# A selective-scan and sign-weight MLP kernel on eight cores: half of the partial sums added on POOL ahead of the transposes, and the first tile of x normalized from one load

## The edit

A step's four slots of sums are two pairs. A new POOL instruction per step, `add_halves`, adds the second pair into the first (128x1024 f32), and `z_trans` then transposes dx and two slots: 12 matmuls for 20. The pieces of the end of a step stand 0.5 to 1.5 positions later. Tile 0 gets its own normalization, `first_ln`: its 512 rows of x are loaded once, whole, into the not yet used activation buffer `hid`; ACT squares and DVE sums; the normalized values are transposed through two PSUM areas in turn and evicted by DVE; the projections run after each row block and B and C are stored once. The constants load on ACT's queue and POOL casts the two projection weights. B and C of tile 0 come back in six broadcasts, the first two of two rows each, where there were four of eight rows. The MLP units begin at position 0 where they began at -12. Left out below: the small operations of the statistics, which move without change but for a wait on DVE's sums, the code of tile 0 in `plan_ln`, semaphores, and waits that keep `hid`, `f_t` and the PSUM banks until tile 0's new pieces are done with them.

```diff
--- before.py
+++ after.py
@@ -32,7 +32,7 @@
 LB = 4
 NWR = 4
 NLD = 3
-P0 = -12
+P0 = 0
 GAP0 = 2.7
 GAP = (NPOS + 12 - P0 - UPT * GAP0) / (NU - UPT)
 
...
@@ -163,31 +164,42 @@
             return tk[name, i] if i >= 0 else None
 
 
-        tk["wx0"] = dma(ld[:, 0:2048], wx_d[:, 0:2048], s_cst)
-        dma(ld[:, 2048:2560], wx_d[:, 2048:2560], s_cst)
...
+        hidf = hid[:, :].bitcast(F32)
+        wx_f, wdt_f = hidf[:, 0:2560], hidf[:, 2560:4608]
+
+        def x0(ts):
+            return hidf[:, 8192 + ts * 2048:8192 + (ts + 1) * 2048]
+
+        for ts in range(4):
+            tk["x0", ts] = dma(x0(ts), x_d[ts * 128:(ts + 1) * 128, :], s_x0[ts])
+
+        def const(to, of):
+            return done(ACT.dma_start(to, of), s_cst, 16)
+
+        const(idb[:, :], idb_d[:, :])
...
+        const(wx_f, wx_d[:, :])
+        const(wdt_f, wdt_d[:, :])
...
+        tk["cst"] = const(idf[:, :], idf_d[:, :])
...
+        def make_constants():
+            need(POOL, tk["cst"])
+            tk["wx"] = done(POOL.tensor_copy(wx_sb[:, :], wx_f), s_pool)
+            tk["wdt"] = done(POOL.tensor_copy(wdt_sb[:, :], wdt_f), s_pool)
+            t = done(ACT.activation(negA[:, :], negA[:, :], AF.Exp), s_act)
+            need(ACT, t)
+            done(ACT.mul(negA[:, :], negA[:, :], cv_sb[:, 2:3]), s_act)
+            t = done(ACT.mul(dsos[:, :], dsos[:, :], osc_sb[:, 0:1]), s_act)
+            need(ACT, t)
 
 
...
@@ -221,6 +233,103 @@
                 else:
                     at(jobs[i - NLD][0], load)
                 at(pos, run)
+
...
+        chain = (chain0, chain1, chain2, chain3, chain4)
+
+
+
+        ps_trs = (ps_tr, ps_z[:, 0:256].bitcast(BF16))
+
+        def first_ln():
+            for ts in range(4):
+                for hf in range(2):
+                    c = ts * 2 + hf
+                    buf = x0(ts)[:, hf * 1024:(hf + 1) * 1024]
+                    need(ACT, tk["x0", ts], tk.get("junk"))
+                    tk["junk"] = done(ACT.activation(xnt[:, 0:1024], buf, AF.Square,
+                                                     accum_out=ln[:, c:c + 1]), s_act)
+                    need(DVE, tk["x0", ts])
+                    tk["sum0"] = done(DVE.reduce_sum(ln[:, 8 + c:9 + c], buf, axis=AX.X), s_dve)
+            need(ACT, tk["cst"], tk["junk"])
+            for fn in chain:
+                fn()
+            for i in range(16):
+                ts, g = divmod(i, 4)
+                need(ACT, tk["ln_nmr"], past("xT", i - 2))
+                tk["xnt", 0, i] = done(ACT.activation(
+                    xnt[:, (i % 2) * 512:(i % 2 + 1) * 512], x0(ts)[:, g * 512:(g + 1) * 512],
+                    AF.Identity, scale=ln[:, 44 + ts:45 + ts], bias=ln[:, 48 + ts:49 + ts]),
+                    s_act)
+                if i == 1:
+                    make_constants()
+                need(PE, tk["xnt", 0, i], tk["cst"], past("ev0", i - 2))
+                for b in range(4):
+                    o = (i % 2) * 512 + b * 128
+                    ins = PE.transpose(ps_trs[i % 2][:, b * 128:(b + 1) * 128],
+                                       xnt[:, o:o + 128], idb[:, :])
+                tk["xT", i] = done(ins, s_pe)
+                need(DVE, tk["xT", i])
+                to = xn[:, ts * 2048 + g * 512:ts * 2048 + (g + 1) * 512]
+                tk["ev0", i] = tk["xT_ev", 0, ts] = done(
+                    DVE.tensor_copy(to, ps_trs[i % 2][:, 0:512]), s_dve)
+                if g == 3:
+                    need(SP, tk["ev0", i])
+                    tk["xs", 0] = dma(scr_x[0, ts], xn[:, ts * 2048:(ts + 1) * 2048], s_xs)
+                    need(PE, tk["ev0", i], tk["wx"])
+                    for lo, hi, o in ((128, 160, 512), (0, 128, 0)):
+                        for c in range(NDC):
+                            ins = PE.matmul(
+                                ps_f[0:hi - lo, o + ts * 128:o + (ts + 1) * 128],
+                                wx_sb[:, c * 160 + lo:c * 160 + hi],
+                                xn[:, ts * 2048 + c * 128:ts * 2048 + (c + 1) * 128],
+                                start=(c == 0), stop=(c == NDC - 1))
+                        if lo:
+                            tk["bc_mm"] = done(ins, s_pe)
...
+            bc0 = f_t[0:32, 0:256].bitcast(BF16)
+            need(DVE, tk["bc_mm"])
+            tk["ps_free", -1] = done(DVE.tensor_copy(bc0, ps_f[0:32, 512:1024]), s_dve)
+            need(SP, tk["ps_free", -1])
+            tk["bs", 0] = tk["bs0"] = dma(scr_bc[0].rearrange("(r t) -> r t", r=32), bc0, s_bs)
+            need(ACT, tk["dr_mm"])
+            tk["ps_free", -2] = tk["dr", 0] = done(ACT.copy(dr[:, 0:TT], ps_f[:, 0:512]), s_act)
+
+        at(-200, first_ln)
 
 
...
+            for i, fn in enumerate(chain):
                 at(base + 78 + 2 * i, fn)
 
 
...
@@ -366,14 +438,16 @@
                 tk["xn", k] = dma(xn[:, ts * 2048:(ts + 1) * 2048], scr_x[k, ts], s_xl)
 
 
-        def load_bct(k, i):
+
+        def load_bct(k, lo, hi, i):
             if k > 0:
-                last = 16 * (16 * k - 1) + (i % 2) * 8 + 7
-                need(SP, tk["Bu", last] if i < 2 else tk["w", last])
+                last = 16 * (16 * k - 1) + hi % 16 - 1 if hi % 16 else 256 * k - 1
+                need(SP, tk["Bu", last] if lo < 16 else tk["w", last])
             need(SP, tk["bs", k])
-            tk["bct", k, i] = dma(bct[:, i * 4096:(i + 1) * 4096],
-                                  scr_bc[k, i * 4096:(i + 1) * 4096].partition_broadcast(128),
-                                  s_bct[i])
+            t = dma(bct[:, lo * TT:hi * TT],
+                    scr_bc[k, lo * TT:hi * TT].partition_broadcast(128), s_bct[i])
+            for row in range(lo, hi):
+                tk["bct", k, row] = t
 
 
         def load_xc(s):
...
@@ -489,7 +563,15 @@
                 t = done(POOL.dma_start(ac, w, accum_op=ALU.add), s_add[i], 16)
             else:
                 t = done(POOL.tensor_tensor(ac, ac, w, ALU.add), s_pool)
-            tk["add", g] = tk["w_free", i] = tk["acc", s] = t
+            tk["add", g] = tk["w_free", i] = t
+
+        def add_halves(s):
+
+            g = 16 * s + 15
+            a = acc[:, (s % 2) * 2048:(s % 2 + 1) * 2048]
+            need(POOL, tk["add", g], tk["add", g - 2])
+            tk["acc", s] = done(POOL.tensor_tensor(a[:, 0:2 * TT], a[:, 0:2 * TT],
+                                                   a[:, 2 * TT:4 * TT], ALU.add), s_pool)
 
 
         def load_xz(s):
@@ -503,11 +585,11 @@
         def z_trans(s):
             need(PE, tk["acc", s], tk["dx", s], tk.get("z_free"), tk["cst"])
             ac = acc[:, (s % 2) * 2048:(s % 2 + 1) * 2048]
-            src = [dx[:, :]] + [ac[:, i * TT:(i + 1) * TT] for i in range(4)]
+            src = [dx[:, :]] + [ac[:, i * TT:(i + 1) * TT] for i in range(2)]
             for i, a in enumerate(src):
                 for b in range(4):
                     ins = PE.matmul(ps_z[:, b * 128:(b + 1) * 128], a[:, b * 128:(b + 1) * 128],
-                                    idf[:, :], start=(i == 0 and b == 0), stop=(i == 4),
+                                    idf[:, :], start=(i == 0 and b == 0), stop=(i == 2),
                                     is_transpose=True, skip_group_check=True)
             tk["zT", s] = done(ins, s_pe)
 
...
@@ -631,21 +713,21 @@
                 s_os[s % 2])
 
 
-        for k in range(NT):
+        for k in range(1, NT):
             plan_ln(k, 256 * (k - 1))
         for m in range(UPT):
             for hf in range(2):
                 job(unit_pos(m) - 1, w_d[m, :, hf * 1024:(hf + 1) * 1024], sign_half(m, hf))
         set_jobs()
 
-        for i in range(4):
-            at(-15, lambda i=i: load_bct(0, i))
+        for i, (lo, hi) in enumerate(((0, 2), (16, 18), (2, 8), (18, 24), (8, 16), (24, 32))):
+            at(-15, lambda i=i, lo=lo, hi=hi: load_bct(0, lo, hi, i))
         for k in range(1, NT):
             e = 256 * k
-            at(e - 9 - LB + 0.6, lambda k=k: load_bct(k, 0))
-            at(e - 9 + 0.6, lambda k=k: load_bct(k, 2))
-            at(e - 1 - LB + 0.6, lambda k=k: load_bct(k, 1))
-            at(e - 1 + 0.6, lambda k=k: load_bct(k, 3))
+            at(e - 9 - LB + 0.6, lambda k=k: load_bct(k, 0, 8, 0))
+            at(e - 9 + 0.6, lambda k=k: load_bct(k, 16, 24, 1))
+            at(e - 1 - LB + 0.6, lambda k=k: load_bct(k, 8, 16, 2))
+            at(e - 1 + 0.6, lambda k=k: load_bct(k, 24, 32, 3))
         for s in range(STEPS):
             p = 16 * s
             at(p - 20, lambda s=s: load_xc(s))
@@ -653,10 +735,10 @@
             at(p - 11 + 0.5, lambda s=s: softplus(s))
             at(p - LB, lambda s=s: get_u(s))
             at(p + 6.5, lambda s=s: get_dx(s))
-            at(p + 12, lambda s=s: load_xz(s))
-            at(p + 20, lambda s=s: z_trans(s))
-            at(p + 22.5, lambda s=s: z_add(s))
-            at(p + 24, lambda s=s: z_store(s))
+            at(p + 13, lambda s=s: load_xz(s))
+            at(p + 21.5, lambda s=s: z_trans(s))
```

(90 more changed lines are left out.)

## The computation

```python
xn = layernorm(x)                                   # x: (16, 2048, 2048) f32, over the last axis
# selective scan, R = 128, N = 16 states per channel
xz = xn @ W_xproj.T                                 # -> delta_r (128), B (16), C (16)
delta = softplus(delta_r @ W_dt.T + b_dt)
h_t = exp(delta_t * A) * h_{t-1} + delta_t * B_t * xn_t      # A = -exp(A_log), per channel and state
y_t = sum_n h_t[n] * C_t[n]  + xn_t * D_param
# MLP with weights reduced to their signs
hidden = relu((xn @ sign(up).T) * up_scale)         # 2048 -> 8192
ffn = (hidden @ sign(down).T) * down_scale * output_scale    # 8192 -> 2048
out = x + y + ffn
```

## Where the time went without the edit

| | |
|---|---|
| median of 3 runs | 4478.99 us (4468.6 to 4482.78) |
| profiled execution | 4480.77 us, span of its slowest core 4479.7 us |
| busy, share of that span | PE 92%, DVE 85%, POOL 81%, ACT 59% |
| cores | spans of 4458.2 to 4479.7 us, granted clock 0.971 to 0.975 |
| chain that ended last | PE 67%, DMA 15%, issue 5%, ACT 5%, DVE 5% |
| its largest lines | MLP matmuls L582 59%, weight loads ld<-w 9%, transposes of the sums L509 5% |

### Profiler output for the unedited kernel

The page is one execution under the profiler, slowest core; times in us unless marked ns, Lnnn a source line. Parts: engine busy times, 40 slices in busy tenths (PEclk is TensorE's granted clock), DMA queues, the critical chain, the costliest instruction groups (busy, mean ns, idle before and its releaser), DMA issues.

```text
span 4479.7 us, 73684 instructions; the slowest of 8 cores (4458.2 to 4479.7 us)
## 1 busy us (share of the span) xinstructions
PE 4102.2 (92%) x21120; PEld 2061.5 (46%) x21120; DVE 3824.6 (85%) x3328; ACT 2639.6 (59%) x4718; POOL 3611.5 (81%) x2972
## 2 busy tenths in 40 slices
PE   2677776679999999999999999999999999999999
PEld 1333332335554455545554455544554455544454
DVE  0677777679989999999989988898998999999997
ACT  4787866656645665466544665466654765445542
POOL 0788887668878888888888888788887888888886
PEclk8999989889999999999999999999999999999999
DMA  5888889987688777886788777886788867886776
GB/s 172 243 247 242 259 272 278 272 228 181 174 239 210 184 184 190 233 227 169 183 211 229 195 182 185 242 217 158 186 202 229 210 165 190 206 220 157 167 179 173
DMA packets 622097, 928.44 MB, mean 207 GB/s; under 512 B 109568, under 2 KB 371968, under 8 KB 617344
## 3 DMA queue, kind: packets, MB, share of 16 engines
q1 hardware_dynamic: 557184, 688.82, 50.5%
q0 software_dynamic: 64512, 234.91, 28.1%
HBM read 570.98 MB, written 117.70 MB: 154 GB/s over the span
## 4 chain that ended last, share of the span: by engine, by line
PE 67%; DMA 15%; issue 5%; ACT 5%; DVE 5%; POOL 1%; SPq 1%; DVEq 0%; ACTq 0%; POOLq 0%
PE ps_f L582 59%; DMA ld<-w 9%; PE ps_z L509 5%; DVE ps_h L444 4%; DMA zf<-scr_z 2%; ACT wr L539 2%; PE ps_m L336 1%; ACT ps_h L421 1%; DMA scr_z<-xz 1%; DVE w_t L478 1%; DMA wr<-scr_w 1%; PE ps_z L606 1%; DMA acc<-w_t 1%; SPq L157 1%; PE ps_m L309 1%
## 5 line engine op out<-in xcount | busy, mean ns | idle before, releaser
L429 POOL TENSOR_TENSOR Bu<-u,bct 128x512 f32<-128x512 f32 x2048 | 2374.4, 1192 | 415.4 <-DVE ps_h L444 382.8
L582 PE MATMUL ps_f<-hid,wr 128*128 128x512 bf16 x8192 | 1859.9, 385 | 154.7 <-ACT st L455 108.1
L582 PE MATMUL ps_f<-xn,wr 128*128 128x512 bf16 x8192 | 1843.5, 384 | 141.0 <-ACT st L455 70.7
L444 DVE TENSOR_TENSOR_SCAN ps_h<-ps_h,st,Bu 128x512 f32<-128x512 f32 x1536 | 1901.0, 1275 | 57.5 <-ACT ps_h L421 56.7
L421 ACT ACTIVATE ps_h<-delta,negA 128x512 f32<-128x512 f32 x2048 | 1334.0, 684 | 458.9 <-DVE w_t L478 259.8
L582 PEld LDWEIGHTS ps_f<-hid,wr 128*128 128x128 fp8e4 x8192 | 805.3, 99 | 1117.6 <-issue 232.6
L582 PEld LDWEIGHTS ps_f<-xn,wr 128*128 128x128 fp8e4 x8192 | 799.7, 99 | 1115.6 <-issue 217.2
L478 DVE TENSOR_TENSOR w_t<-ps_h,bct 128x1024 f32<-128x1024 f32 x768 | 940.0, 1224 | 78.1 <-DMA acc<-w_t 2.3
L444 DVE TENSOR_TENSOR_SCAN ps_h<-ps_h,Bu 128x512 f32<-128x512 f32 x512 | 602.8, 1216 | 222.2 <-ACT ps_h L421 208.0
L491 POOL TENSOR_TENSOR acc<-acc,w_t 128x1024 f32<-128x1024 f32 x320 | 752.4, 2351 | 22.2 <-DVE w_t L478 15.7
L489 POOL DMA_DIRECT2D acc<-w_t x448 | 393.3, 878 | 304.6 <-DVE w_t L478 184.4
(11 more groups left out here) (41 smaller groups left out, 1145.7 us busy)
## 6 DMA issues: line engine op xcount, KB each, us to landing
acc<-w_t POOLq DMA_DIRECT2D x448, 512.0 KB, 6.3
wr<-scr_w SPq DMA_DIRECT2D x896, 256.0 KB, 3.7
ld<-w SPq DMA_DIRECT2D x256, 512.0 KB, 6.2
ld<-x SPq DMA_DIRECT2D x128, 512.0 KB, 5.3
bct<-scr_bc SPq DMA_DIRECT2D x32, 1024.0 KB, 8.5
scr_w<-wr SPq DMA_DIRECT2D x128, 256.0 KB, 6.7
xz<-x SPq DMA_DIRECT2D x128, 256.0 KB, 6.5
scr_z<-xz SPq DMA_DIRECT2D x128, 256.0 KB, 5.1
```

The source lines that it names most:

```text
L429: tk["Bu", g] = done(POOL.tensor_tensor(Bu[:, b * TT:(b + 1) * TT], u_t[:, :], bct[:, n * TT:(n + 1) * TT], ALU.mult), s_pool)
L444: tk["scan", g] = done(DVE.tensor_tensor_scan(h, h, Bu[:, b * TT:(b + 1) * TT], first, ALU.mult, ALU.add), s_dve)
L582: ins = PE.matmul(ps_f[:, b * 512:(b + 1) * 512], W[:, i * 128:(i + 1) * 128], rhs, start=(i == 0 and (up or q == 0)), stop=(i == 15 and ( ...
```

## Timing with the edit

Change in run time: -1.6%.

Two runs of the changed kernel took 4406.05 and 4407.20 us; the kernel before took 4480.7 us in the median of four runs, one more than in the table of the section on the time before. The ratio is 0.984, 95% interval 0.981 to 0.987: 74 us faster, 58 to 85 us by the interval. On a second chip the ratio was 0.985 (0.983 to 0.987).

The account below looks back on a forecast made before the run. The prediction took loads of f32 weights to bound the kernel first and PE from about 1,000 us on. From 4479 us it took off 72 (97 less 25 for waits) and 38 at the start: 4369, given as 4368, between 4325 and 4430.

Parts of the forecast that it names:

- PE bounds the later tiles, and eight transposes less free 97 us: From about 1,000 us to the end PE sets the pace; eight of 20 transposes less save 0.94 us a step, 97 us.
- 25 us lost to new waits, since three engines that full do not mesh: Steady stage: with PE, POOL at 94% and DVE at 93% so full, new waits take 25 us off the gain.
- the term for the later tiles: Steady stage, to the end: 97 us off PE less 25 us for new waits leaves 72 us saved.
- The start brings 38 us: Start: normalization, weight stream and scan each come about 40 us sooner; the weight stream carries most of it on, 38 us.
- Nothing charged for POOL in tile 0: Tile 0: POOL's extra 2.35 us a step lies beside a stream bound by loads, so it costs nothing more.
- POOL pacing everything, 4645 us: Whole kernel: all 128 added POOL passes show, 301 us against 97 and 38 saved, about 4645 us; chance of slower 0.06.

## Looking back

### Why the prediction was right in its way and too large in its sum

The forecast was 4368 us, 4325 to 4430, as 72 us saved in the later tiles and 38 at the start; the kernel took 4406 us, 74 less than before. The later tiles, from the end of the f32 weight loads to the end of the kernel, gave 53 us in the median of the cores, the first stage 21.

The main cause of the gain is the eight transposes less in each step. With the four slots transposed again, and all else of the change kept, the kernel took 4467 to 4474 us, on a chip on which the kernel before took 4489 us; the changed kernel took 4413 to 4421 us on another, on which the kernel before took 4483 to 4489 us. On that second chip the new start alone (20 transposes, the MLP units at their old position) took 4470 to 4472 us, ratio 0.9965, interval 0.9946 to 0.9985. So of the change's 68 us there the new start accounts for 16, and about 51 are due to the transposes and to the unit position that goes with them.

- **PE bounds the later tiles, and eight transposes less free 97 us.** Right. PE was busy for 99% of the third quarter before; a step's transposes went from 2.18 to 1.31 us between MLP matmuls, 0.87 us where 0.94 was taken from busy time, about 93 us in 107 steps.
- **25 us lost to new waits, since three engines that full do not mesh.** The mechanism was right, this term too small: of 93 us freed the tiles kept 53. Stalls of PE in the later tiles, read from the gaps between its weight loads, grew from about 40 to 76 us. POOL's new add is a good part of it: with the add left out and still 12 transposes the kernel took 4392 to 4398 us, 21 to 25 us less by the ratios to the kernel before, PE's stalls were 57 us, and the 46 us were gone that VectorE's scans with a carried state had waited for POOL's products. The rest, 17 us over the 40 of before, stays without a cause of its own; which queue hands the scan's lateness on to PE was not tried.
- **What was left out: the units' new position.** The MLP units begin 12 scan positions later than before, which the forecast did not price. It is worth some 26 us, but only together with the transposes: with 12 transposes and POOL's add, units at the old position took 4443 to 4448 us where the changed kernel took 4413 to 4421 (on two chips, without an interval); with 20 transposes both positions took some 4470 us. The scan enters the later tiles 11 positions further on; that this pays once its side shares the pace fits these numbers and is argued from them. So the forecast came as near as it did partly by luck: with the old start and unit position the add and the fewer transposes gave 31 us (4456 to 4458 us, beside one run of the kernel before at 4489), and without the new position the error of the term for the later tiles would have been larger.
- **The start brings 38 us.** This term was too large. Normalization, weight stream and scan were each taken to come about 40 us sooner. The scan came 56 us sooner, but the weight loads, which bound the first stage, had their first block turned into signs 26 us sooner and their last 23 us sooner (67.8 for 94.2 us, 932.9 for 956.3). The values were normalized from 34.8 us on, only 14 us sooner; before it was from 48.9 on, and the 52.55 us that the forecast took for its first was a later piece of the chain. The four loads of x and eleven constants ran at the same time, and the small operations of the statistics waited 4.4 us for the last constant, which landed 24 us after its issue, at 32.4 us.
- **Nothing charged for POOL in tile 0.** Right, as far as is shown. POOL was up to 99% busy there, and yet steps 4 to 16 took 446 us in the median of the cores after and 450 before; with the new start they took 458 to 460 us without the add and 446 to 459 with it, and with the old start 455 with the add alone.
- **POOL pacing everything, 4645 us.** It did not come: of 301 us that the adds take, 21 to 25 show in the time.

### What to carry to other kernels

Work moved from the engine that paces to one with idle time is paid back in part as soon as that engine nears the pace: here POOL at 84% went to 91%, and of some 93 us taken off PE 36 came back as its stalls, about half of them owed to the moved work. Where two streams of work run side by side, as the scan and the MLP units do here, look at which one a change makes the slower, and let that one run further ahead: the same 12 positions of the scan were worth nothing while PE set the pace and some 26 us when the scan's side shared it. In a stage bound by a stream of loads, look at when that stream starts: of the 26 us by which the loads came sooner 23 were left at the stage's end, and the scan's 56 us brought no more there.

### What the runs showed of the hardware that was not expected

An engine that is busy almost all the time need not set a stage's time. POOL from 300 to 400 us, before and then after:

```profile
300.00:400.00 100.00, 67.66 (x302) 29.94 (x301) 76.66 (x66) 80.68 (x133) 89.89 (x65) 0.94 0.85 242
```

```profile
300.00:400.00 100.00, 71.91 (x334) 32.49 (x338) 81.22 (x71) 81.89 (x134) 99.02 (x68) 0.91 0.88 253
```

The fifth number is POOL's busy time. It rose from 90 to 99 of 100 us, and the stage, in whose chain the weight loads are the largest line (37.3% before), ended 21 us sooner.

More work on POOL did not slow DVE's instructions: the carried scans took 1275 and 1277 ns in the mean, and POOL's products 1192 and 1200 ns in the mean. The Trainium skill ("GPSIMD Engine Reference", Specifications) says that POOL shares its SBUF interfaces with DVE and that they contend with DVE instructions that have two SBUF inputs or use a two-port mode; the scans read one operand of full size from PSUM and one from SBUF, and these rows show no contention for them.

PE's granted clock in the later tiles was at half (1.2 of 2.4 GHz) for longer in the kernels in which PE stalled more: 7 us of the stretch before, 10 with four slots transposed again, 20 without POOL's add, 29 after, and no more than that, 26 to 29, in the two that stalled longer (units at -12, and the add alone); medians of the cores, from the records of the clock (the windows show 1.00 and 0.99 before and after). If PE had work throughout, that cost half of it, by this estimate 3 us before and 15 after.
